# The first loads in pieces and in another order, two subtractions one step later, and other opening bursts

## The diff under test

Layer 0's first loads: x and the weights are loaded in pieces, each with its own semaphore, in the order x of element 0, context 0, weights part 0 (256 KB of the 640), columns, context 1, weights parts 1 and 2, x of element 1. The split of element 0 waits only for its own pieces, and its remainders are taken by VectorE instead of GpSimd. Weights parts 1 and 2 are split within steps -3 and -2. The projections p0 and p1 stand one step earlier than context 1's transposition. Instead of 9 + 2 + 2 + 2 identity blocks with waits among them there are 4 and 3 without. In the wide phase GpSimd's two subtractions for the next MLP come one step later, behind the next head's normalisation.

```diff
-    opening = {-5: ("c", 0), -4: ("c", 1), -3: ("p0", 0), -2: ("p1", 0), -1: ("v", 0), 1: ("p2", 0), 3: ("p3", 0), 7: ("v", 1)}
+    opening = {-5: ("c", 0), -4: ("p0", 0), -3: ("p1", 0), -2: ("c", 1), -1: ("v", 0), 1: ("p2", 0), 3: ("p3", 0), 7: ("v", 1)}
...
+    WEIGHTS_AT = (-3, -2)
...
-            sp.dma_start(X[:, :, :], x_dram.rearrange("b p l -> p b l")).then_inc(x_in, 16)
+            def load_x(k):
+                sp.dma_start(X[:, k], x_dram[k]).then_inc(x_in[k], 16)
+
+            def load_weights(part):
+                sp.dma_start(weight_part(w_raw, part), weight_part(w_dram, part)).then_inc(w_in[part], 16)
+
+            load_x(0)
             load(0)
+            load_weights(0)
+            sp.dma_start(cols[:, :], cols_dram).then_inc(cols_in, 16)
             load(1)
-            sp.dma_start(w_raw[:, :], w_dram).then_inc(weights, 16)
-            sp.dma_start(cols[:, :], cols_dram).then_inc(weights, 16)
+            load_weights(1)
+            load_weights(2)
+            load_x(1)
...
-            for k in range(BATCH):
+            for k in range(1, BATCH):
                 pool.wait_ge(x_hi, 2 * k + 2)
...
-                act.wait_ge(x_in, 16)
+                act.wait_ge(x_in[k], 16)
+                act.activation(xcs[:, k % 2, 0, 0], x_row(k), ACT.Copy).then_inc(x_hi, 1)
                 act.wait_ge(c_in[k % 2], 16 * (k // 2 + 1))
-                act.activation(xcs[:, k % 2, 0, 0], x_row(k), ACT.Copy).then_inc(x_hi, 1)
                 act.activation(xcs[:, k % 2, 0, 1], c_raw[:, k % 2], ACT.Copy).then_inc(x_hi, 1)
...
-            split(0)
-            act.wait_ge(weights, 32)
-            for part in range(3):
+            def weights_hi(part):
+                act.wait_ge(w_in[part], 16)
                 act.activation(weight_part(w[:, 0], part), weight_part(w_raw, part), ACT.Copy).then_inc(w_hi, 1)
+
             act.activation(ident_r[:, :], ident[:, :], ACT.Copy).then_inc(ident_set, 1)
...
+            split(0)
+            weights_hi(0)
+            act.wait_ge(cols_in, 16)
             act.wait_ge(v_ones, 2)
             for s in STEPS:
                 use(s - 1)
+                if s in WEIGHTS_AT:
+                    weights_hi(WEIGHTS_AT.index(s) + 1)
...
-            for part in range(3):
+            def weights_lo(part):
...
+            for n, source in enumerate((x_row(0), c_raw[:, 0])):
+                dve.wait_ge(x_hi, n + 1)
+                dve.tensor_tensor(xcs[:, 0, 1, n], source, xcs[:, 0, 0, n].bitcast(F32), ALU.subtract)\
+                    .then_inc(x_lo_first, 1)
+            weights_lo(0)
+            dve.wait_ge(cols_in, 16)
...
                 use(s - 1)
+                if s in WEIGHTS_AT:
+                    weights_lo(WEIGHTS_AT.index(s) + 1)
...
-                if s == -3:
-                    keep_busy(pe, psS[:, 0], ident, 9)
-                    pe.wait_ge(weights, 32)
-                    keep_busy(pe, psS[:, 0], ident, 2)
-                    pe.wait_ge(w_hi, 1)
-                    keep_busy(pe, psS[:, 0], ident, 2)
-                    pe.wait_ge(w_lo, 1)
-                    keep_busy(pe, psS[:, 0], ident, 2)
+                if s == -5:
+                    keep_busy(pe, psS[:, 0], ident, 4)
+                if s == -4:
+                    keep_busy(pe, psS[:, 0], ident, 3)
...
-                if head(s - 1) in NEXT_SPLIT:
-                    following.pool(pool, "split", NEXT_SPLIT.index(head(s - 1)))
+                if head(s - 2) in NEXT_SPLIT:
+                    following.pool(pool, "split", NEXT_SPLIT.index(head(s - 2)))
```

More of the change, by code:

```diff
@@ L409, in layer0_phase @@
         psW = [t.bank(f"psW{i}") for i in range(2)]
-        (weights, x_in, w_hi, w_lo, x_hi, x_lo, proj, rounded, stacked, vproj, v_set, v_ones, scored,
+        (cols_in, w_hi, w_lo, x_hi, x_lo_first, x_lo, proj, rounded, stacked, vproj, v_set, v_ones, scored,
          peaked, p_hi, p_lo, q_built, q_set, eased, expd, pved, o_out, o_turned, r_done, normed, a_turned, a_hi, a_lo,
          outp, x_set, c_turned, c_hi, c_lo, gate, zeroed, ident_set) = [
-            t.sem(n) for n in ("weights x_in w_hi w_lo x_hi x_lo proj rounded stacked vproj v_set v_ones scored "
+            t.sem(n) for n in ("cols_in w_hi w_lo x_hi x_lo_first x_lo proj rounded stacked vproj v_set v_ones scored "
                                "peaked p_hi p_lo q_built q_set eased expd pved o_out o_turned r_done normed a_turned "
@@ L416, in layer0_phase @@
         c_in = [t.sem(f"c_in{i}") for i in range(2)]
+        x_in = [t.sem(f"x_in{i}") for i in range(BATCH)]
+        w_in = [t.sem(f"w_in{i}") for i in range(3)]
         block = ctx.enter_context(nc.Block())
@@ L669, in bank_free, with x_ready @@
                     pe.wait_ge(stacked, 2 * (rank[k, int(name[1])] + 1))
+            def x_ready(k):
+                if k == 0:
+                    pe.wait_ge(x_lo_first, 2)
+                else:
+                    pe.wait_ge(x_lo, 2 * k)
             def use(s):
@@ L691, in use @@
                         pe.wait_ge(w_lo, 2)
-                    pe.wait_ge(x_lo, 2 * k + 2)
+                    x_ready(k)
                     for j in range(LB):
```

## The program it belongs to

```python
# block 0, per batch element; x, context: 128 channels x 256; 16 heads of 8 channels
q, k, v = Wq @ x, Wk @ context, Wv @ context
o = softmax(q_h^T k_h * 8 ** -0.5) @ v_h^T        # for each head h, over 256 positions
x = x + Wo @ concat(o) + bo
...
# block 2: two of these with 16 heads of 128, then the MLP
x = x + (softmax(q @ k^T / sqrt(128)) @ v) @ wo + bo
h = layer_norm(x)
x = x + gelu(h @ w_fc1 + b_fc1) @ w_fc2 + b_fc2
```

## Baseline

| | before |
|---|---|
| time, median of 3 runs | 362.55 us (361.75 to 363.49) |
| the profiled execution's own time | 365.17 us |
| its span, slowest core (core 7) | 363.6 us |
| spans of the 8 cores | 353.0 to 363.6 us |
| TensorE / VectorE / ScalarE / GpSimd busy | 83% / 54% / 51% / 50% of the span |
| first matmul of scores | 20.78 us |
| mean granted TensorE clock, core 7 | 0.946 |

### Profiler output for the unedited kernel

The page is one execution under the profiler, slowest core; times in us unless marked ns, Lnnn a source line. Parts: engine busy times, 40 slices in busy tenths (PEclk is TensorE's granted clock), DMA queues, the critical chain, the costliest instruction groups (busy, mean ns, idle before and its releaser), DMA issues. The chain is left out here.

```text
span 363.6 us, 8190 instructions; the slowest of 8 cores (353.0 to 363.6 us)
## 1 busy us (share of the span) xinstructions
PE 302.1 (83%) x2472; PEld 271.1 (75%) x2472; DVE 195.7 (54%) x393; ACT 187.2 (51%) x445; POOL 180.2 (50%) x188
## 2 busy tenths in 40 slices
PE   2769998598979998897789998899978787799763
PEld 1748777487868987886689997799968787687542
DVE  0277767753356722487455554455542495369824
ACT  2355657545546365380478881488771471135440
POOL 4033538834534989181177772387554360037701
PEclk9998999969998999999999999999996996889986
DMA  4633244464550483033150233032312120000000
GB/s 116 209 103 88 89 106 156 117 147 87 100 162 16 88 206 129 4 119 117 47 173 27 96 113 115 2 118 59 92 41 103 49 84 0 3 0 2 1 2 29
DMA packets 13977, 30.14 MB, mean 83 GB/s; under 512 B 2672, under 2 KB 8560, under 8 KB 13424
## 3 DMA queue, kind: packets, MB, share of 16 engines
q1 hardware_dynamic: 13936, 29.63, 29.1%
HBM read 29.36 MB, written 0.26 MB: 81 GB/s over the span
## 5 line engine op out<-in xcount | busy, mean ns | idle before, releaser
L2241 POOL TENSOR_TENSOR l_probs<-l_probs,l_rden 128x256 f32<-128x256 f32 x32 | 19.6, 612 | 24.1 <-DVE l_rden L2334 23.9
L2275 ACT ACTIVATE l_probs<-l_psS,l_peak 128x129 f32<-128x129 f32 x64 | 23.1, 368 | 16.2 <-DVE l_peak L2314 16.1
L44 PE MATMUL l_psW<-hT,w_shared 128*128 128x256 f32 x156 | 24.7, 299 | 2.7 <-PEq L282 1.7
L533 ACT ACTIVATE l_probs<-l_psT 128x1024 f32<-128x1024 f32 x16 | 16.4, 1024 | 18.4 <-PE l_psT L759 18.4
L2112 POOL TENSOR_TENSOR l_w_odd<-stage,l_w_odd 128x512 fp32r<-128x512 f32 x16 | 20.5, 1281 | 8.7 <-ACT l_w_odd L2108 8.7
L2314 DVE TENSOR_REDUCE l_peak<-l_psS 128x2 f32<-128x258 f32 x32 | 13.7, 427 | 18.9 <-PE l_psS L2395 18.8
L2323 DVE TENSOR_SCALAR l_q_t<-l_psW,l_bq 128x256 f32<-128x256 f32 x32 | 15.5, 484 | 15.1 <-PE l_psW L44 15.1
L44 PEld LDWEIGHTS l_psW<-hT,w_shared 128*128 128x128 f32 x156 | 20.5, 195 | 3.9 <-issue 3.4
L2411 PE MATMUL l_psA<-l_probsT,kv_v 128*128 128x128 f32 x128 | 20.4, 282 | 1.6 <-ACT l_probsT L2284 1.4
L220 POOL TENSOR_TENSOR kv_w_odd<-stage,kv_w_odd 128x512 fp32r<-128x512 f32 x11 | 14.1, 1282 | 15.3 <-ACT kv_w_odd L209 15.3
L1603 POOL TENSOR_TENSOR l_s_sb<-l_s_sb,l_peak 128x1024 f32<-128x1024 f32 x8 | 15.2, 1897 | 12.6 <-DVE l_peak L1674 12.6
(11 more groups left out here) (277 smaller groups left out, 869.2 us busy)
## 6 DMA issues: line engine op xcount, KB each, us to landing
stage<-in_l_kv SPq DMA_DIRECT2D x16, 512.0 KB, 4.4
stage<-in_l_qo SPq DMA_DIRECT2D x16, 512.0 KB, 4.6
kv_rows<-in_l_vrows SPq DMA_DIRECT2D x32, 128.0 KB, 4.8
stage<-in_m_w SPq DMA_DIRECT2D x4, 1024.0 KB, 5.6
stage<-in_l_w SPq DMA_DIRECT2D x2, 512.0 KB, 6.0
stage<-in_l_w SPq DMA_DIRECT2D x1, 640.0 KB, 6.3
l_rows<-in_l_rows SPq DMA_DIRECT2D x1, 384.0 KB, 4.6
kv_v<-in_l_w SPq DMA_DIRECT2D x1, 320.0 KB, 3.2
```

Source lines behind the costliest of these rows:

```text
L44: ins = pe.matmul(out, lhs(a), rhs(b), start=first and n == 0, stop=last and n == len(terms) - 1)
L533: act.activation(probs[:, m:m + 2], psT[:, :, :].rearrange("p h (k q) -> p h k q", k=LB), ACT.Exp, scale=SCALE).then_inc(expd, 1)
L2241: pool.tensor_tensor(p, p, rden[:, h % 2].rearrange("p (b a) -> p b a", a=1) .to_broadcast([P, GROUP, P]), ALU.mult).then_inc(normed, 1)
L2275: ins = act.activation(probs[:, h % 2, b], psS[h % 2][:, b, 0:KEYS], ACT.Exp, bias=peak[:, h % 2, b:b + 1], accum_out=den[:, h % 2, b:b + 1])
```

## Expected

The prediction took the kernel to wait for one late item in both the opening and the wide phase's end. Gains of 6 + 3 = 9 us, less half a microsecond, gave 354.0 us, range 350.0 to 358.8.

## Measured

The kernel now needs 2.6% less time.

The changed kernel takes 354.0 us, the median of 4 runs (351.24 to 357.29), against 362.88 us for the kernel before beside it (361.75 to 363.49). The ratio is 0.974 with a 95% interval of 0.968 to 0.980. Ratios here leave out disturbed runs, which are some per cent slower, mostly with a lower granted clock on one die, while the medians given do not.

The account below looks back on a forecast made before the run.

Parts of the forecast that it names:

- The total, 9 us less half a microsecond of collisions: Whole kernel: 6 us from the opening plus 3 us from the wide phase's end, less half a microsecond for small collisions.
- the clock's term: End of the wide phase: 0.7 us from part of TensorE's stretch at a granted clock of 0.53 going too.
- The column constants as the late item: Opening: the small column constants, not the weights, released ScalarE, idle for 5.53 us, to round the first weights at 13.32 us.
- The opening, 6 us: Layer 0's opening: chain begins at about 7.5 to 9 us, first scores at about 14.5 us instead of 20.78, 6 us earlier.
- The opening's gain passed through the layer unchanged: Layer behind the first scores: nothing there is tied to absolute time, so the opening's 6 us pass through.
- The end of the wide phase, 2.3 us of wait and 0.7 us of clock: Last head: normalising before GpSimd's subtractions gives 2.3 us; less TensorE idling may remove part of the 0.53-clock stretch, 0.7 us.
- The subtractions still ended in time: End of the wide phase: turned round, the subtractions still end at about 276.5 us, well before the statistics need GpSimd.
- The strongest way to a slower kernel, TensorE at 1.2 GHz in the opening: Opening layer: shorter bursts could leave TensorE at 1.2 GHz, ending at about 365 us; slower kernel given 0.03.
- The price of about 11 us: Opening layer: cost if TensorE's low clock, as in 4 us at 0.57, held for some 20 us more.

## Looking back

### Why the prediction was right, and where it was wrong

The main cause of the 8.9 us (362.88 to 354.0 us) is two gains, which together make up 7 to 8 us of it. The first scores come 3.9 us earlier in the mean of the 8 cores, because ScalarE waits for 256 KB of weights, third in the queue, instead of for all the weights and the column constants together: rounding starts at 7.36 us instead of 11.21 us, 3.85 us earlier, and the chain behind it kept its length (7.43 and 7.47 us). And the end of the wide phase is 3.87 us shorter (9.33 to 5.46 us), because GpSimd normalises the last head before the two subtractions. Put in alone, the opening gave a ratio of 0.988 (0.9795 to 0.9964) and the two subtractions 0.9856 (0.9755 to 0.9956). The product is 0.974, the measured ratio. The mean of the 8 cores' spans, which scatters less than the slowest core's time, fell from 357.2 us by 3.3 us with the opening alone, by 4.5 us with the two subtractions alone and by 9.1 us with both, over the runs that enter the ratios; the single gains add up to 7.8 us of these 9.1.

Not all of it arises at these two places. In the profiled executions the mean span fell by 9.0 us, of which 7.1 us had been gained by the addition into X at the end of the wide phase. Behind it the time to the end fell from 81.8 to 80.0 us in the mean, and with it the granted clock from 20 to 40 us behind the addition rose from 0.77 to 0.86. With the subtractions later, the five profiled kernels took 79.7 to 82.5 us there, so these last 1.8 us may be chance, and no run separates them.

- **The total, 9 us less half a microsecond of collisions.** The forecast gain was right, 8.9 us, but partly by luck: the opening's term was too large, the clock's term too small, and the stretch behind the wide phase was in no term.
- **The column constants as the late item.** Half right. The prediction read from the trace, which names what ended ScalarE's idle time, that the constants and not the weights held the rounding. It was true of that run: over the 8 cores the weights landed at about 9.3 us and the constants at 11.1 us. But the constants could not simply be fetched earlier: moved ahead of the second context and the weights, with nothing else changed, they left the start of the rounding at 10.70 us and the ratio at 1.0029, as the weights then landed at 10.6 us. The last of a group of transfers is named in the trace, and moving that one made another the last. What worked was to wait for fewer of them, and smaller ones, and to put them first. With the rest of the opening as changed, whole weights in the new order, waited for without the constants, let the rounding start at 9.12 us, about when they had landed before; the weights in pieces but in the old order gave 8.69 us; pieces and the new order 7.36 us. On this path some 2.1 us of the 3.85 us go with the constants no longer being late and waited for, as the weights themselves landed only 0.2 us earlier, and 1.8 us with the smaller piece. The kernel before with that wait alone taken out was not run. A constant load left at the end then does cost something: with the pieces in the old order ScalarE stood 0.68 to 2.22 us for it.
- **The opening, 6 us.** Right in kind and too large: 3.9 us in the mean. The start at 7.5 to 9 us and first scores at 14.5 us were near what came (7.36 and 14.79 us). The step that failed is the base: the prediction took 20.78 us from core 7, whose scores were the latest of the 8 cores, while the mean was 18.68 us. On core 7 itself the gain was 5.15 us. The forecast times also leave only 5.5 to 7 us from rounding to scores. Three cores, where TensorE ran fast, took 6.6 us; the other five took 7.48 to 8.13 us.
- **The opening's gain passed through the layer unchanged.** Nearly so: 3.9 us at the first scores, 266.38 - 263.11 = 3.3 us at the last head of the wide phase, some 250 us later, in the mean of the cores.
- **The end of the wide phase, 2.3 us of wait and 0.7 us of clock.** The wait was right, 2.21 us on core 7. The clock was mis-sized: 1.93 us. In the kernel before TensorE stood idle for 2.27 us before the last head's transposition and did its last matmuls behind that at a granted clock of 0.53; after the change the same work ran at 1.00. Five kernels with the subtractions later took 5.46 to 5.48 us there on all 40 cores; three with them earlier took 7.67 to 9.92 us on 24 cores. The subtractions still ended in time, as the prediction said, 2.07 us before GpSimd's statistics.
- **The strongest way to a slower kernel, TensorE at 1.2 GHz in the opening.** It came in part, and cost little. On four of the 8 cores the first twelve projection matmuls took 2.90 us instead of 1.65 us, and on core 7 the slow rate lasted to about 27 us. Core 7 took 8.13 us from rounding to scores, core 0, with 1.65 us, took 6.65 us. Yet core 7's lead of 5.15 us at the first scores was 5.87 us at the last head of the wide phase. The price of about 11 us was not worked out: 20 us at a clock of 0.57 lose 20 x 0.43 = 8.6 us of full-rate time. With more identity matmuls in the gaps the chain took 6.97 us in the mean, and the kernel 354.72 us, no less than without them. On page "TensorE: Matmul & The Clock Gate" the Trainium skill (Part 1) has the lower clock as the default, which activity releases. The trace agrees so far: in the kernel before, twelve of these matmuls took 1.65 us behind bursts that stretched, with gaps, over some 8 us. In the changed kernel, behind bursts from 4.34 to 8.1 us (much alike on all cores), they took 1.65 us on three cores and 2.47 to 2.90 us on five, and what decided between these is not shown.

It stays open why the weights, when the constants were moved ahead of them and they were issued half a microsecond later, took 6.64 us to land instead of 5.79 us (means of 8 cores). On page "DMA: Bandwidth & Descriptors" the Trainium skill says, under "Queues, rings and completion order", that each DMA engine takes a queue's descriptors in order. The trace agrees as to order: issued behind the weights, the 2 KB of constants landed 1.8 us behind them; issued ahead of them, they landed at 6.15 us and the weights at 10.61 us. But those 0.85 us stay without a cause that a run here shows. Nor is it separated how the new order brought the first piece's rounding from 8.69 to 7.36 us: the piece had 256 KB fewer ahead of it, and SyncE issued it 0.96 us earlier.

### What to carry to other kernels

At the start of a kernel, wait for the smallest piece that lets the first real work begin, and put it early; here both were needed (9.12 us with the order alone, 8.69 us with the pieces alone, 7.36 us with both). A trace names the last of several transfers; what the wait for it is worth shows only when it alone is changed, and moving it can delay the next. On an engine that takes work in order, put a long preparation for the next phase behind the short step that others wait for, and count the clock that TensorE loses behind the wait as well as the wait (1.93 us and 2.21 us here). Read the term of a sum from all cores, not from the one that happened to be last.

### What the runs showed of the hardware that was not expected

The granted clock in the windows of these profiles can't be trusted in the first stretch. In the changed kernel cores 0 and 7 both show 1.00 around their first projections, with the same twelve matmuls at 137 and 242 ns each (1.65 and 2.90 us). First the window and the matmuls of core 0, then two windows of core 7, and the matmuls in the second of them from its timeline:

```profile
9.10:12.10 3.00, 1.67 (x13) 1.52 (x13) 1.24 (x5) 1.93 (x4) 0.00 (x0) 1.00 0.98 274
```
```profile
9.12 1.65 PE L44 MATMUL l_psW<-l_xcs,l_w 128*128 128x256 f32 x12 [1.02 <-DVE l_w L616]
```
```profile
9.10:12.10 3.00, 2.90 (x12) 2.63 (x12) 0.57 (x3) 0.99 (x2) 0.00 (x0) 1.00 0.94 265
23.20:26.40 3.20, 3.20 (x19) 2.98 (x21) 0.61 (x3) 0.69 (x1) 1.97 (x2) 1.00 0.16 18
```
```profile
23.45 2.76 PE L44 MATMUL l_psN<-cT,hT 128*128 128x256 f32 x12
...
27.89 1.58 PE L44 MATMUL l_psN<-kv_w_odd,cT 128*128 128x256 f32 x12
```

The same twelve matmuls took 2.76 us in the kernel before as well, in a window with a granted clock of 0.57, and the next twelve of this size took 1.58 us. So core 7 very likely ran at the lower level, 1.2 GHz, while the column still showed the upper one. On core 0 the column falls to 0.50 from 16 to 20 us:

```profile
16.00:20.00 4.00, 4.00 (x19) 3.03 (x18) 1.97 (x4) 1.77 (x3) 1.27 (x1) 0.50 0.79 244
```

In these openings the duration of a known matmul is the better clock. On page "TensorE: Matmul & The Clock Gate" the Trainium skill (Part 1, "Seeing it yourself") warns that the clock's events in a trace have been seen to be unreliable. This trace agrees: 1.00 stands over 137 ns and 242 ns alike.

The other surprise is the 2 KB of column constants: issued right behind 640 KB of weights they landed 7.15 us after their issue and 1.8 us behind the weights; issued ahead of them they took 3.1 us (means of 8 cores).
